# Second pass of a graph layer: row-major sums, one-hots as the loaded operand, and returned rows in two rounded parts

## The chip, the cores and the metric

The kernel runs on one core of one Trainium2 chip. The metric is the device time of one execution in microseconds. TensorE is PE in the profile (its weight loads are PEld), VectorE is DVE, ScalarE is ACT, GpSimd is POOL and SyncE, which issues transfers, is SP.

## What is computed

One layer over 3125 nodes with 256 channels and 50,000 edges, which are sorted by target `dst`. The part that the change touches is the pair of weighted sums over edges and the gates that read them:

```python
feat_in = h @ W_in + b_in
feat_out = h @ W_out + b_out
a_in = jax.ops.segment_sum(feat_in[src] * iw[:, None], dst, num_segments=N)
a_out = jax.ops.segment_sum(feat_out[dst] * ow[:, None], src, num_segments=N)
a = jnp.concatenate((a_in, a_out), axis=1)
xi = a @ W_x2i + b_x2i
hh = h @ W_h2h
...
input_gate = jax.nn.sigmoid(i_i + h_i)
new_gate = jnp.tanh(i_n + h_n)
h = new_gate + input_gate * (h - new_gate)
```

Beside it stands an attention-like mixing part, and behind it a feed-forward part with four experts. All of it is in 32-bit floats.

## The kernel before

The 3125 rows are 25 tiles of 128 (`NB`), in 5 stretches of 5 tiles (`NG`, `GN` = 640 rows). The 50,000 edges are 98 groups of 512 (`NQ`, `QE`), each of 4 columns of 128 (`QC`). An **entry** is a pair of one group and one tile that the group touches; each direction has 123 of them (`ENT`), listed at run time in `entry_tab`. Since many low-numbered nodes are targets, the "in" entries begin with about one group per entry and end with several tiles per two groups: by the drawn `dst`, entry 39 (counted from 0) is group 36, entry 79 group 67 and entry 91 group 76.

**First pass.** For each entry PE multiplies a tile of node rows by a weighted one-hot (L1207), ACT stages the result (L848), and POOL scatters the rows by source with indirect DMAs (L674). The dense parts of the layer (DVE L1557 to L1692 among them) are interleaved here.

**Second pass**, a loop over 123 **slots** (`slot_plan`). Slot i does "in" entry i, and one or two "out" entries beside it (4 per 3 slots), so all 123 out entries are done after slot 91; slots 92 to 122 carry 40 gate products (`gate_part`) instead. Its parts:

- POOL gathers the source rows with 4 indirect DMAs per group (L686), 392 in all, into a ring of 4 groups in `XROW` (`GATH`). It says that a group has landed (`s_gl`) from inside the next group, and waits until the ring's slot has been read.
- ACT picks the edge columns (L879, L880), multiplies the gathered rows by the edge weight (L889, four activations of 128x256 into `GW_ROWS`), and picks the keys of the out entries (L895).
- DVE builds a one-hot of 128x512 for the in entry (L1716, `OHW`) and for the out entry (L1723, `OHC`).
- PE multiplies: rows are the loaded operand, the one-hot is streamed, 8 products of 128 columns per entry (L1236 in, L1245 out). The sum comes out with channels on partitions.
- DVE adds it to `AGG_in` (L1737) or `AGG_out` (L1746). SP loads the out rows (L544) into a ring of four (`CROW`).

An engine runs its instructions in program order. In a slot DVE does: one-hot of in entry i+1, sum of in entry i, and for each out entry c: one-hot of c+1, sum of c.

**Tail.** For each of 5 stretches PE does 8 gate products (L1002), transposes and the feed-forward products; ACT and DVE work between them (L1757 on).

Of the kernel before, what the change touches and what calls it, by code (L numbers as in the profile page):

```python
# [4 lines left out]
N, C, E = 3125, 256, 50000  # L5
P = 128
NB = -(-N // P)
# [3 lines left out]
GB = 5  # L11
# [81 lines left out]

def slot_plan():
# [3 lines left out]
    for s in range(ENT):  # L98
        upto = min(ENT, (4 * s + 6) // 3)
        products = 0  # L100
        if upto == ENT and done == ENT:
            left = ENT - s
            products = -(-(8 * NG - made) // left)
        slots.append((range(done, upto), range(made, made + products)))
        done, made = upto, made + products
    assert done == ENT and made == 8 * NG
# [3 lines left out]
def gps_layer(nc, x, src, dst, ew_in, ew_out, gamma, beta, W_in, b_in, W_out, b_out, W_x2i, b_x2i,  # L110
              W_h2h, Wqkv, Wproj, bproj, ln_g, ln_b, Wg1, bg1, Wg2, bg2, sW1, sb1, sW2, sb2, sW3,
              sb3, eW1, eb1, eW2, eb2, eW3, eb3, gW, gb, out):
    f32, i32, bf16 = mybir.dt.float32, mybir.dt.int32, mybir.dt.bfloat16
# [4 lines left out]
    with ctx:  # L118
# [18 lines left out]
        F1 = sb("AGG_out", [P, NB * KC * (P + 1)])  # L137
        RING = sb("rings", [P, 8208])
        DEN = sb("dense", [P, 5120])
# [35 lines left out]
        AIN = cut(F0, 0, KC, NP)  # L175
        VROW = cut(F1, 0, NB, KC, P + 1)
        AOUT = cut(F1, 0, KC, NP)
# [3 lines left out]
        YSUM = [AOUT[:, 0], AOUT[:, 1], OG[:, 0], OG[:, 1]]  # L181
# [8 lines left out]
        OHC = [cut(RING, o, QC, P) for o in (2 * QE, 3 * QE)]  # L190
# [161 lines left out]
        s_gs = sem("gathered_rows_weighted")  # L352
        s_b2 = sem("in_sums_multiplied")
        s_b2a = sem("in_sums_added")
        s_crow = [sem(f"rows_back{k}") for k in range(4)]
# [212 lines left out]
        def _(gp):  # L568
# [137 lines left out]
        def _(act):  # L706
# [152 lines left out]

            def gate_part(n):  # L860

                g, q = divmod(n, 8)
# [9 lines left out]
                act.activation(YSUM[m][:, g * GN + h * HN:g * GN + (h + 1) * HN], bank[b][:, 0:HN], ACT.Copy).then_inc(free[b], 1)  # L872

            for i, (outs, parts) in enumerate(slot_plan()):
# [1018 lines left out]
```

## Time and profile before

| | before |
|---|---|
| median of 3 runs | 1426.46 us (1415.36 to 1428.99) |
| profiled execution, its own time | 1427.47 us |
| its span | 1425.7 us |
| instructions | 28192 |
| PE busy | 1224.7 us (86%), PEld 1011.4 us (71%) |
| POOL busy | 848.4 us (60%), 870 instructions |
| DVE busy | 650.1 us (46%) |
| ACT busy | 567.1 us (40%) |
| mean granted TensorE clock | 0.942 |

The program has three stretches in time: preparation and first pass up to about 608 us, second pass to about 1166 us, tail to the end. Shares over the whole span mix them, so the second pass is read by itself. A row's busy time counts execution only; waiting for a semaphore stands as idle time before an instruction, with the name of what ended it. The time of an indirect DMA on POOL is that of its issue, not of its transfer.

### The profile page before, as it was taken

How to read it: one execution, taken by the hardware profiler on the slowest of the kernel's cores; microseconds unless marked ns; L12 is line 12 of the kernel's file. 1: busy time of each engine (PE TensorE's matmuls, PEld its weight loads, DVE VectorE, ACT ScalarE, POOL GpSimd, SP SyncE). 2: the span in 40 equal slices, each digit the busy share in tenths (PEclk: the TensorE clock that was granted, in tenths of full speed). 3: DMA queues.
4: the chain of work that ended last, by engine and by line, in shares of the span. 5: the costliest groups of instructions: out<-in, count | busy, mean ns of one | idle time of the engine just before them, and what ended most of it. 6: DMA issues, size and time to landing. Idle time of an engine off the chain costs nothing.

```text
span 1425.7 us, 28192 instructions
## 1 busy us (share of the span) xinstructions
PE 1224.7 (86%) x7237; PEld 1011.4 (71%) x7237; DVE 650.1 (46%) x1479; ACT 567.1 (40%) x1490; POOL 848.4 (60%) x870
## 2 busy tenths in 40 slices
PE   2466779888889999558898999899999998999977
PEld 1344557666677777357898999899988876666755
DVE  5874323332535433424454555555533335453432
ACT  6222334333522333233444445555555553224312
POOL 4677777777767765677777777777776711100100
PEclk9986899999999999879999999999999999999979
DMA  6465576666769996567777878788843300100100
GB/s 185 135 208 185 196 228 222 213 220 225 231 200 366 303 289 226 177 217 234 248 243 229 253 247 266 246 259 260 259 145 93 105 13 19 37 28 10 38 19 17
DMA packets 120356, 259.98 MB, mean 182 GB/s; under 512 B 22402, under 2 KB 46856, under 8 KB 120200
## 3 DMA queue, kind: packets, MB, share of 16 engines
q1 hardware_dynamic: 81256, 153.84, 34.9%
q0 software_dynamic: 37632, 103.01, 21.7%
q8 instruction: 66, 1.08, 0.3%
q10 hardware_dynamic: 1312, 1.31, 0.3%
q14 instruction: 90, 0.74, 0.2%
HBM read 196.36 MB, written 61.74 MB: 181 GB/s over the span
## 4 chain that ended last, share of the span: by engine, by line
PE 51%; POOL 18%; issue 15%; DMA 6%; DVE 4%; ACT 3%; ACTq 2%; POOLq 2%; DVEq 0%; SPq 0%
PE low_banks L1207 13%; PE bank L1002 12%; POOL XROW L686 12%; PE low_banks L1236 6%; POOL rows_by_source L674 6%; PE low_banks L1002 6%; DMA XROW<-xn_rows,source_rows 4%; PE low_banks L1245 3%; PE bank L1097 3%; ACT rings L889 2%; PE bank L1160 2%; DMA rows_by_source<-rings,places_by_source 2%; POOLq L660 1%; ACTq L409 1%; DVE AGG_in L1389 1%
## 5 line engine op out<-in xcount | busy, mean ns | idle before, releaser
L674 POOL DMA_INDIRECT rows_by_source<-rings,places_by_source x392 | 404.7, 1032 | 157.1 <-issue 115.5
L686 POOL DMA_INDIRECT XROW<-xn_rows,source_rows x392 | 395.7, 1010 | 138.7 <-issue 106.5
L1207 PE MATMUL low_banks<-XROW,rings 128*128 x984 | 277.7, 431 | 67.5 <-ACT rings L850 35.6
L889 ACT ACTIVATE rings<-XROW,small 128x256 f32 x492 | 209.7, 496 | 257.0 <-POOLq L690 185.2
L1236 PE MATMUL low_banks<-rings 128*128 128x128 f32 x1968 | 245.9, 279 | 48.8 <-ACT rings L889 48.7
L1236 PEld LDWEIGHTS low_banks<-rings 128*128 128x128 f32 x1968 | 235.7, 195 | 58.0 <-issue 53.2
L848 ACT ACTIVATE rings<-low_banks x123 | 125.6, 1021 | 362.3 <-PE low_banks L1207 265.2
L1207 PEld LDWEIGHTS low_banks<-XROW,rings 128*128 128x128 f32 x984 | 198.2, 212 | 99.7 <-issue 71.7
L1245 PE MATMUL low_banks<-rings 128*128 128x128 f32 x1968 | 237.0, 277 | 0.0
L1245 PEld LDWEIGHTS low_banks<-rings 128*128 128x128 f32 x1968 | 229.5, 194 | 0.2 <-issue 0.2
L1487 DVE SCALAR_TENSOR_TENSOR rings<-rings,target_no 128x512 f32<-128x512 f32 x123 | 91.3, 744 | 130.6 <-PE low_banks L1207 125.2
L1723 DVE TENSOR_TENSOR rings<-ramp,small 128x512 f32<-128x512 f32 x123 | 84.6, 688 | 81.4 <-ACT small L895 81.3
L1737 DVE TENSOR_TENSOR AGG_in<-AGG_in,low_banks 128x256 f32 x123 | 51.8, 421 | 131.5 <-PE low_banks L1236 131.4
L1716 DVE TENSOR_TENSOR rings<-ramp,small 128x512 f32<-128x512 f32 x123 | 85.2, 693 | 6.5 <-ACT small L880 6.4
L1746 DVE TENSOR_TENSOR AGG_out<-AGG_out,low_banks 128x256 f32 x123 | 51.8, 421 | 73.0 <-PE low_banks L1245 66.4
L698 POOL TENSOR_TENSOR small<-small 128x5 f32<-128x5 f32 x4 | 4.7, 1174 | 119.9 <-DVE small L1807 119.9
L1002 PE MATMUL bank<-XH,dense 128*128 128x320 f32 x208 | 62.2, 433 | 0.0
L1056 PEld LDWEIGHTS low_banks<-zero_bf 1*128 1x128 bf16 x246 | 14.5, 94 | 65.2 <-issue 58.3
L1002 PEld LDWEIGHTS bank<-XH,dense 128*128 128x128 f32 x208 | 39.6, 190 | 13.6
L701 POOL TENSOR_TENSOR XH<-XH,rings 128x640 f32<-128x640 f32 x10 | 15.2, 1540 | 55.5 <-ACT rings L948 55.5
L1097 PE MATMUL bank<-dense,XH 128*128 128x256 f32 x200 | 47.8, 387 | 0.0
L1097 PEld LDWEIGHTS bank<-dense,XH 128*128 128x128 f32 x200 | 38.9, 195 | 6.7 <-issue 1.3
(326 smaller groups left out, 1374.0 us busy)
## 6 DMA issues: line engine op xcount, KB each, us to landing
rings<-rows_by_source SPq DMA_DIRECT2D x123, 514.0 KB
rings<-edges_by_target SPq DMA_DIRECT2D x123, 512.0 KB, 5.2
rows_by_source<-rings,places_by_source POOLq DMA_INDIRECT x392, 4.4
XROW<-xn_rows,source_rows POOLq DMA_INDIRECT x392
xn_rows<-XROW SPq DMA_DIRECT2D x5, 640.0 KB, 8.9
x_plus_mix_rows<-AGG_in SPq DMA_DIRECT2D x5, 640.0 KB, 8.6
x_again<-x_plus_mix_rows SPq DMA_DIRECT2D x5, 640.0 KB, 4.4
AGG_in<-in_x SPq DMA_DIRECT2D x4, 640.0 KB, 8.1
```

The source lines that it names most:

```text
L674: gp.indirect_dma_start(row_dram[:, :], On(ap=ADDR[:, k:k + 1], axis=0), GST[q % 4][:, j, :], None).then_inc(s_sc[q % 4], 16)
L686: gp.indirect_dma_start(GATH[q % 4][:, j, :], None, xn_dram[:, :], On(ap=SRCI[:, k:k + 1], axis=0)).then_inc(s_ga[q % 4], 16)
L848: act.activation(rows[:, :, 1:C], ps[:, :, 1:C], ACT.Copy)
L889: last = act.activation(GW_ROWS[i % 2][:, j, :], GATHF[:, ds(at, C)], ACT.Copy, scale=RELW[:, i % 4, j:j + 1])
L1002: last = mm(ps[0:parts, 0:cols], w, m, start=n == 0, stop=n == len(pairs) - 1)
L1097: last = mm(ps[:, (j % 2) * C:(j % 2 + 1) * C], XH[:, k, n:n + P], Wq[:, k, first_col:first_col + C], start=k == 0, stop=k == KC - 1)
L1207: last = mm(low[:, ds((slot + (j * C + 1)).with_bounds(min_val=j * C + 1, max_val=1025 + j * C), C - 1)], OHT[i % 2][:, j * P:(j + 1) * P] ...
L1236: last = mm(bank[i % 2][:, k * P:(k + 1) * P], GW_ROWS[i % 2][:, j, k * P:(k + 1) * P], OHW[i % 2][:, j, :], start=j == 0, stop=j == QC - 1)
L1245: last = mm(bank[2 + c % 2][:, k * P:(k + 1) * P], CROW[c % 4][:, j, k * P:(k + 1) * P], OHC[c % 2][:, j, :], start=j == 0, stop=j == QC - 1)
L1487: v.scalar_tensor_tensor(OHT[i % 2], BC[i % 3][:, 0, :], target_no[:, i:i + 1], BC[i % 3][:, 1, :], ALU.is_equal, ALU.mult).then_inc(s_oht, 1)
L1716: v.tensor_tensor(OHW[i % 2], ramp[:, :].unsqueeze(1).to_broadcast([P, QC, P]), REL[:, i % 4, :].unsqueeze(2).to_broadcast([P, QC, P]), AL ...
L1723: v.tensor_tensor(OHC[i % 2], ramp[:, :].unsqueeze(1).to_broadcast([P, QC, P]), KEYC[:, i % 4, :].unsqueeze(2).to_broadcast([P, QC, P]), A ...
```

## The change

Three things are changed in the second pass. **Orientation:** the one-hot is now the loaded operand and 256 columns of rows are streamed, so the sums come out with nodes on partitions; "in" reads the gathered rows straight from the ring and has the edge weight in the one-hot (four TENSOR_SCALAR of 128x128 with two scalar operands each, is_equal and multiply). **Out rows in two parts:** ACT writes each returned row rounded to the type float32r (`CTOP`), DVE subtracts it from the row and writes the rest, also rounded, in place (`CREST`), and PE multiplies both by the same one-hot, 8 products of 256 columns in float32r. **Turning back:** the gate products want channels on partitions, so 5 stretches of each sum are transposed on PE and copied back by ACT: for "out" as 15 more parts in slots 92 to 122, for "in" in the tail. POOL waits for the in product (`s_b2`) instead of the weighting by ACT (`s_gs`).

```diff
...
+def part_list():
+
+    def turns(g):
+        return [("turn", g, w) for w in range(3)]
+
+    parts = turns(0)
+    for g in range(NG):
+        parts += turns(g + 1) if g + 1 < NG else []
+        parts += [("gate", g, q) for q in range(8)]
+    return parts
+
+
+PARTS = part_list()
...
+            products = -(-(len(PARTS) - made) // left)
...
+        AIN_ROWS = cut(F0, 0, NB, C)
+        AIN = [cut(F0, g * GB * C, KC, GN) for g in range(NG)]
         VROW = cut(F1, 0, NB, KC, P + 1)
-        AOUT = cut(F1, 0, KC, NP)
+        AOUT_ROWS = cut(F1, 0, NB, C)
+        AOUT = [cut(F1, g * GB * C, KC, GN) for g in range(NG)]
...
-        GW_ROWS = [cut(RING, o, QC, C) for o in (4 * QE, 6 * QE)]
+        OHC = [cut(RINGR, o, QC, P) for o in (2 * QE, 3 * QE)]
+
+        CTOP = [cut(RINGR, o, QC, C) for o in (4 * QE, 6 * QE)]
         CROW = [cut(RING, 4096 + s * GST_N, QC, GW) for s in range(4)]
+        CREST = [cut(RINGR, 4096 + s * GST_N, QC, GW) for s in range(4)]
...
-                slot = (g & 3) * (QC * C)
-                if i >= 2:
-                    act.wait_ge(s_b2, i - 1)
-                act.wait_ge(s_pick, i + 1)
-                act.wait_ge(s_gl, g + 1)
-                apart(act)
-                for j in range(QC):
-                    at = (slot + j * C).with_bounds(min_val=j * C, max_val=3 * QC * C + j * C)
-                    last = act.activation(GW_ROWS[i % 2][:, j, :], GATHF[:, ds(at, C)], ACT.Copy, scale=RELW[:, i % 4, j:j + 1])
-                last.then_inc(s_gs, 1)
...
+                    if c >= 2:
+                        act.wait_ge(s_cm, c - 1)
+                    act.activation(CTOP[c % 2], CROW[c % 4][:, :, 0:C], ACT.Copy).then_inc(s_top, 1)
...
-                pe.wait_ge(s_gs, i + 1)
-                for k in range(KC):
-                    for j in range(QC):
-                        last = mm(bank[i % 2][:, k * P:(k + 1) * P], GW_ROWS[i % 2][:, j, k * P:(k + 1) * P], OHW[i % 2][:, j, :],
-                                  start=j == 0, stop=j == QC - 1)
+                pe.wait_ge(s_gl, g + 1)
+                apart(pe)
+                for j in range(QC):
+                    at = (slot + j * C).with_bounds(min_val=j * C, max_val=3 * QC * C + j * C)
+                    last = mm(bank[i % 2][:, 0:C], OHW[i % 2][:, j, :], GATHF[:, ds(at, C)], start=j == 0, stop=j == QC - 1)
                 last.then_inc(s_b2, 1)
                 for c in outs:
                     if c >= 2:
                         pe.wait_ge(s_ca, c - 1)
-                    pe.wait_ge(s_ohc, c + 1)
-                    for k in range(KC):
-                        for j in range(QC):
-                            last = mm(bank[2 + c % 2][:, k * P:(k + 1) * P], CROW[c % 4][:, j, k * P:(k + 1) * P], OHC[c % 2][:, j, :],
-                                      start=j == 0, stop=j == QC - 1)
+                    pe.wait_ge(s_rest, c + 1)
+                    for j in range(QC):
+                        mm(bank[2 + c % 2][:, 0:C], OHC[c % 2][:, j, :], CTOP[c % 2][:, j, :], start=j == 0, stop=False)
+                        last = mm(bank[2 + c % 2][:, 0:C], OHC[c % 2][:, j, :], CREST[c % 4][:, j, 0:C],
+                                  start=False, stop=j == QC - 1)
...
+            turned_in = [turns_in(0), turns_in(1)]
             gates(0)
             for g in range(NG):
                 pe.wait_ge(s_mix, (g + 1) * KC)
@@ -1274,6 +1334,8 @@
                     last.then_inc(full[b], 1)
                 if g < NG - 1:
                     gates(g + 1)
+                if g + 2 < NG:
+                    turned_in.append(turns_in(g + 2))
...
-                v.tensor_tensor(OHW[i % 2], ramp[:, :].unsqueeze(1).to_broadcast([P, QC, P]),
-                                REL[:, i % 4, :].unsqueeze(2).to_broadcast([P, QC, P]), ALU.is_equal).then_inc(s_ohw, 1)
+                for j in range(QC):
+                    last = v.tensor_scalar(OHW[i % 2][:, j, :], ramp[:, :], REL[:, i % 4, j:j + 1], RELW[:, i % 4, j:j + 1],
+                                           ALU.is_equal, ALU.mult)
+                last.then_inc(s_ohw, 1)
 
             def onehots_out(i):
                 dve.wait_ge(s_key, i + 1)
@@ -1722,6 +1786,8 @@
                     dve.wait_ge(s_cm, i - 1)
                 v.tensor_tensor(OHC[i % 2], ramp[:, :].unsqueeze(1).to_broadcast([P, QC, P]),
                                 KEYC[:, i % 4, :].unsqueeze(2).to_broadcast([P, QC, P]), ALU.is_equal).then_inc(s_ohc, 1)
+                dve.wait_ge(s_top, i + 1)
+                v.tensor_tensor(CREST[i % 4][:, :, 0:C], CROW[i % 4][:, :, 0:C], CTOP[i % 2].bitcast(f32), ALU.subtract).then_inc(s_rest, 1)
...
-                    gp.wait_ge(s_gs, group_entries(q - 4))
+                    gp.wait_ge(s_b2, group_entries(q - 4))
```

DVE in the second pass, before: one slot with one out entry, from the sum of an out entry (L1746) to the one-hot of the in entry after next (L1716). `low_banks` are the accumulators.

```order
710 L1746 TENSOR_TENSOR AGG_out<-AGG_out,low_banks 128x2x128
711 L1716 TENSOR_TENSOR rings<-ramp,small 128x512 [waits in_sums_multiplied,edge_columns_picked]
712 L409 TENSOR_LOAD entry_tab
713 L409 ISA x2
714 L1737 REGISTER_ALU [waits in_sums_added,in_sums_multiplied]
715 L1737 ISA
716 L1737 TENSOR_TENSOR AGG_in<-AGG_in,low_banks 128x2x128
717 L1723 TENSOR_TENSOR rings<-ramp,small 128x512 [waits out_sums_multiplied,source_keys_picked]
```

The same place after the change; `rounded_rings` is the same memory as `rings` seen as float32r, and the second TENSOR_TENSOR on it (L1790) is the subtraction.

```order
639 L1779 TENSOR_SCALAR rings<-ramp,small 128x128 [waits in_sums_multiplied,edge_columns_picked]
640 L1779 TENSOR_SCALAR rings<-ramp,small 128x128 x3
641 L435 TENSOR_LOAD entry_tab
642 L435 ISA x2
643 L1803 REGISTER_ALU [waits in_sums_added,in_sums_multiplied]
644 L1803 ISA
645 L1803 TENSOR_TENSOR AGG_in<-AGG_in,low_banks 128x256
646 L1787 TENSOR_TENSOR rounded_rings<-ramp,small 128x512 [waits out_sums_multiplied,source_keys_picked]
647 L1790 TENSOR_TENSOR rounded_rings<-rings,rounded_rings 128x4x256 [waits upper_parts_ready]
```

One instruction of 128x512 has become four of 128x128, and behind each out one-hot stands one more instruction of 128x1024 that also waits for ACT.

PE after the change, one slot with one out entry: the in product waits for the gathered group itself, and the out products alternate between the upper (L1300) and the lower part (L1301).

```order
2626 L1289 ISA [waits weighted_onehot_ready]
2627 L1293 REGISTER_ALU [waits groups_gathered]
2628 L1293 ISA
2629 L1293 MATMUL low_banks<-XROW,rings 128x256
2630 L1293 ISA
2631 L1293 MATMUL low_banks<-XROW,rings 128x256
2632 L1293 ISA
2633 L1293 MATMUL low_banks<-XROW,rings 128x256
2634 L1293 ISA
2635 L1293 MATMUL low_banks<-XROW,rings 128x256
2636 L1300 MATMUL low_banks<-rounded_rings 128x256 [waits lower_parts_ready,out_sums_added]
2637 L1301 MATMUL low_banks<-rounded_rings 128x256
```

Before, the same slot was 8 products of 128 columns on L1236 and 8 on L1245, with no register instructions between them.

## Rows read from the trace of the kernel before

**Rows 1.** Busy time of each engine by stretch (windows): us, busy and count, clock, DMA share

```profile
608.50:816.00 207.50, 173.41 (x1474) 170.37 (x1475) 97.19 (x184) 90.23 (x294) 152.00 (x156) 0.95 0.76 239
816.00:1045.10 229.10, 221.61 (x1956) 220.47 (x1956) 126.55 (x244) 121.32 (x387) 171.83 (x165) 0.99 0.80 255
1045.10:1165.00 119.90, 119.90 (x745) 101.45 (x744) 41.69 (x83) 64.90 (x194) 72.03 (x74) 1.00 0.29 83
1165.00:1425.70 260.70, 236.24 (x1001) 165.78 (x1000) 108.16 (x356) 76.43 (x150) 21.09 (x15) 0.91 0.07 23
```

**Rows 2.** Chain that ended last, 800 to 1060 us: start, us, what

```profile
939.75 3.65 DMA XROW<-xn_rows,source_rows
...
946.19 1.42 POOL XROW L686
...
974.55 2.02 PE low_banks L1236 x16
```

**Rows 3.** Groups by line, 608 to 1165 us: count, busy us, mean ns, idle before

```profile
L686 POOL DMA_INDIRECT XROW<-xn_rows,source_rows x392 | 395.7, 1010 | 138.7 <-issue 106.5 <-ACT rings L889 17.5 <-DMA XROW<-xn_rows,source_rows 14.7
...
L889 ACT ACTIVATE rings<-XROW,small 128x256 f32 x492 | 209.7, 496 | 257.0 <-POOLq L690 185.2 <-PE low_banks L1236 61.4 <-ACT small L880 10.4
...
L1746 DVE TENSOR_TENSOR AGG_out<-AGG_out,low_banks 128x256 f32 x123 | 51.8, 421 | 73.0 <-PE low_banks L1245 66.4 <-issue 6.6
```

**Rows 4.** Windows of line L686 alone, slots 0 to 91: us, POOL busy (count)

```profile
608.50:1045.10 436.60, 323.70 (x319) 0.97 0.78 247
```

**Rows 5.** Windows of line L1737 alone: DVE busy and count of in sums

```profile
608.50:816.30 207.80, 16.49 (x40) 0.95 0.76 239
608.50:1045.20 436.70, 38.43 (x92) 0.97 0.78 247
```

**Rows 6.** Timeline, 874 to 884 us, POOL then DVE: start us, us, line

```profile
875.41 1.38 POOL L686 DMA_INDIRECT XROW<-xn_rows,source_rows  x1 [0.30 <-issue]
877.10 0.94 POOL L686 DMA_INDIRECT XROW<-xn_rows,source_rows  x1 [0.30 <-issue]
878.34 0.95 POOL L686 DMA_INDIRECT XROW<-xn_rows,source_rows  x1 [0.30 <-issue]
...
875.29 0.68 DVE L1716 TENSOR_TENSOR rings<-ramp,small 128x512 f32<-128x512 f32 x1
```

**Rows 7.** Timeline, 380 to 391 us, POOL then DVE, first pass

```profile
380.64 2.25 POOL L674 DMA_INDIRECT rows_by_source<-rings,places_by_source  x1 [0.30 <-issue]
...
390.79 0.96 POOL L674 DMA_INDIRECT rows_by_source<-rings,places_by_source  x1 [0.30 <-issue]
...
380.56 1.49 DVE L1607 TENSOR_TENSOR AGG_in<-AGG_in,KMAX 128x1280 f32<-128x1280 f32 x1
```

**Rows 8.** Timeline, 464 to 469 us, POOL then DVE, first pass

```profile
465.33 0.96 POOL L674 DMA_INDIRECT rows_by_source<-rings,places_by_source  x1 [0.30 <-issue]
...
464.71 1.15 DVE L1648 TENSOR_SCALAR XH<-XH,small 128x640 f32<-128x640 f32 x2
```

**Rows 9.** Groups by line and form, DVE, whole span: busy us, mean ns

```profile
L1607 DVE TENSOR_TENSOR AGG_in<-AGG_in,KMAX 128x1280 f32<-128x1280 f32 x5 | 7.3, 1487 | 0.1
...
L1598 DVE TENSOR_SCALAR CTX<-ident,small 128x128 f32<-128x128 f32 x2 | 0.5, 284 | 0.1
```

**Rows 10.** Timeline of the tail, 1184 to 1192 us, all engines

```profile
1185.97 1.71 DVE L1814 TENSOR_SCALAR rings<-rings,small 128x256 f32<-128x256 f32 x5
...
1190.56 1.25 PE L1011 MATMUL bank<-ident,rings 128*128 128x128 f32 x10
...
1191.19 1.09 ACT L922 ACTIVATE rings<-bank 128x512 f32<-128x512 f32 x2 [14.52 <-PE bank L1011]
```

**Rows 11.** Line L848: duration ns min/median/max of the staging copy of 1020 elements

```profile
L848 ACT ACTIVATE rings<-low_banks x123: 1011/1021/1027, 51.7 to 601.8; - x123
```

**Rows 12.** Chain that ended last, 600 to 1170 us: gate products, and products of one entry

```profile
980.15 1.79 PE low_banks L1236 x16
...
1048.41 2.15 PE low_banks L1002 x8
```

More of the change, by code:

```diff
@@ L102, in slot_plan @@
             left = ENT - s
-            products = -(-(8 * NG - made) // left)
+            products = -(-(len(PARTS) - made) // left)
         slots.append((range(done, upto), range(made, made + products)))
         done, made = upto, made + products
-    assert done == ENT and made == 8 * NG
+    assert done == ENT and made == len(PARTS)
     return slots
@@ L858, in part_bank, with after_turns @@
                 return 8 - PART_BANKS + n % PART_BANKS
+            def after_turns(banks, n):
+                act.wait_ge(s_full[banks[2]], n)
             def gate_part(n):
-                g, q = divmod(n, 8)
+                kind, g, q = PARTS[n]
+                if kind == "turn":
+                    b = part_bank(n)
+                    if q == 0:
+                        last = part_bank(n + 2)
+                        after_turns([b, part_bank(n + 1), last], full[last].n + 1)
+                    full[b].want(act)
+                    if q < 2:
+                        act.activation(AOUT[g][:, q, 0:GN - P], bank[b][:, 0:GN - P], ACT.Copy).then_inc(free[b], 1)
+                    else:
+                        act.activation(AOUT[g][:, :, GN - P:GN], bank[b][:, 0:KC * P].rearrange("p (k n) -> p k n", k=KC),
+                                       ACT.Copy).then_inc(free[b], 1)
+                    return
                 m, h = divmod((q + 4) % 8, 2)
@@ L871, in gate_part @@
                 full[b].want(act)
-                act.activation(YSUM[m][:, g * GN + h * HN:g * GN + (h + 1) * HN], bank[b][:, 0:HN], ACT.Copy).then_inc(free[b], 1)
-            for i, (outs, parts) in enumerate(slot_plan()):
+                act.activation(ysum(m, g)[:, h * HN:(h + 1) * HN], bank[b][:, 0:HN], ACT.Copy).then_inc(free[b], 1)
+            plan_2 = slot_plan()
+            for i, (outs, _) in enumerate(plan_2):
                 g = group_of(entry(act, 0, i))
@@ L896, in _ @@
                                    bias=entry_off[1][:, c:c + 1]).then_inc(s_key, 1)
-                for n in range(max(parts.start - PART_BANKS, 0), parts.stop - PART_BANKS):
+                    if c >= 2:
+                        act.wait_ge(s_cm, c - 1)
+                    act.activation(CTOP[c % 2], CROW[c % 4][:, :, 0:C], ACT.Copy).then_inc(s_top, 1)
+                for n in plan_2[i - 4][1] if i >= 4 else ():
                     gate_part(n)
-            for n in range(8 * NG - PART_BANKS, 8 * NG):
-                gate_part(n)
+            for _, parts in plan_2[ENT - 4:]:
+                for n in parts:
+                    gate_part(n)
             for b in range(8 - PART_BANKS, 8):
@@ L948, in gates, with columns_in @@
                         act.activation(GNN[:, m - 2, :], y, ACT.Tanh, bias=bx[:, m:m + 1]).then_inc(s_gates, 1)
+            def columns_in(g):
+                banks = [(turn_no[0] + k) % 8 for k in range(3)]
+                after_turns(banks, full[banks[2]].n + 1)
+                columns(AIN[g])
             act.wait_ge(s_wc, 1)
+            columns_in(0)
+            columns_in(1)
             gates(0, noted(8))
@@ L1259, in _, with turns_in @@
             jobs[0], state["low"], state["n"] = 0, 0, 8
+            def turns_in(g):
+                return [transposes(lambda j: AIN_ROWS[:, g * GB + j, :], which) for which in range(3)]
             def gates(g):
+                taken(turned_in[g])
                 for q in range(8):
                     m, h = GATE_ORDER[q // 2], q % 2
-                    seg = slice(g * GN + h * HN, g * GN + (h + 1) * HN)
-                    product(HN, [(WC[0][:, k, m * P:(m + 1) * P], AIN[:, k, seg]) for k in range(KC)])
+                    product(HN, [(WC[0][:, k, m * P:(m + 1) * P], AIN[g][:, k, h * HN:(h + 1) * HN]) for k in range(KC)])
+            turned_in = [turns_in(0), turns_in(1)]
             gates(0)
@@ L1735, in _ @@
                     dve.wait_ge(s_b2a, i)
-                o = AIN[:, :, ds(at0, P)]
-                v.tensor_tensor(o, o, bank[i % 2][:, 0:KC * P].rearrange("p (k n) -> p k n", k=KC), ALU.add).then_inc(s_b2a, 1)
+                o = F0[:, ds(at0, C)]
+                v.tensor_tensor(o, o, bank[i % 2][:, 0:C], ALU.add).then_inc(s_b2a, 1)
                 for c in outs:
```

47 lines of the change are left out of this document (30 added, 17 removed).

## Prediction, made blind

> **What bounds the kernel now.** I read the windows first [rows 1]. In slots 0 to 91 (608.5 to 1045.1 us) PE is busy 84% and then 97%, POOL 73% and 75%. In slots 92 to 122 PE is busy for all 119.9 us at full clock. In the tail it is busy 91% (236.24 of 260.7 us). So PE looks like the bound of the whole second pass. The chain of waits says otherwise for slots 0 to 91 [rows 2]: up to about 974 us it runs over gathers on POOL and their landing, and only the last 70 us lie on PE. Counting says the same. POOL started its first gather at 608.9 us. The 40th in sum (entry 39, group 36) was added at 816.3 us [rows 5], when POOL had issued 155 gathers; the group itself needs 4 x 37, and three more are issued before POOL reports it, so PE and DVE are 4 gathers behind, which is landing, product and add. At the 92nd (entry 91, group 76: 311 needed) 319 had been issued, 8 instead of 4 behind [rows 4, 5]. PE's own lateness is thus some 4 gathers, 5 us in 436. **What a change is worth in slots 0 to 91 is read from POOL's pace.**
>
> That pace is (1045.1 - 608.9)/319 = 1.367 us per gather, while an undisturbed one follows the last after 0.95 + 0.30 = 1.25 us [rows 6]. The rest has two parts. Idle time beyond 0.30 (waits for landing and for ACT) is small: in the whole pass 17.5 and 14.7 us of waits, most of which hold the 0.30 too [rows 3]. The other part is longer gathers: 323.7 - 319 x 0.946 = 21.9 us [rows 4], with 0.946 the median. 73 gathers lasted over 0.99 us, and every one of them began while DVE was inside L1716 or L1723, the two one-hots with both inputs in SBUF. One of them: DVE starts 0.68 us of L1716 at 875.29, POOL starts at 875.41 and takes 1.38 us in place of 0.95 [rows 6]. The gather seems to be held until 0.13 us before the DVE instruction ends (875.97 - 0.13 - 875.41 = 0.43). The same rule fits a longer instruction [rows 7]: L1607 of 1.49 us began 0.08 us ahead of an indirect DMA, which took 2.25 us where 0.96 + (1.49 - 0.08 - 0.13) = 2.24 is worked out. So an instruction of length L with two SBUF inputs holds any gather that would start in a window W = L - 0.13, for W/2 on average. In sum: 215 such instructions in slots 0 to 91, W = 0.556, W²/2 = 0.155, gives 33.2 us² over 436 us, or 0.076 us for each of 319 gathers, 24 us. The trace has 21.9 [rows 4].
>
> **The change, part by part.**
>
> *Slots 0 to 91, PE.* The in product has 8 instructions of 256 columns in place of 16 of 128. 320 columns take 2.15/8 = 0.269 us [rows 12], so 256 take 0.215, and the entry 1.72 in place of 1.79 [rows 12]. No row shows float32r. An f32 product is split into two instructions, and each streams 256 columns in 0.215 us. Bounds for the 8 products of an out entry: one instruction each at one column per cycle of 2.4 GHz (0.86 us); one each at the f32 pace of an instruction (1.72); two each (3.44). By these PE needs 2.9, 4.0 or 6.3 us per slot, before 4.2. I take the first; the second would change nothing, as both lie under POOL's pace of about 4.7 per slot. PE has only 5 us to give back here. If its clock falls in the gaps to a mean of 0.8, it needs 3.6 us, still hidden.
>
> *ACT.* L889 goes (1.7 us per slot, of 209.7 in all [rows 3]); a copy of 1024 elements per out entry comes, 1.02 us by L848 [rows 11], about 1.4 per slot. ACT keeps slack.
>
> *DVE.* One one-hot of 0.69 becomes four TENSOR_SCALAR of 128x128. One with a single scalar operand takes 0.284 [rows 9]; five of 256 elements with two operands take 1.71, one after another 0.33 each [rows 10]. Between these I take 0.26 each, 1.03 per slot. New is the subtraction, 128x1024, both inputs in SBUF. From 0.69 for 512 and 1.487 for 1280 elements [rows 6, 9] comes 0.69 + 512 x 1.04 ns = 1.22 us. As instructions overlap by 0.09, a slot costs DVE 1.03 + 0.34 + 4/3 x (0.60 + 1.13 + 0.34) = 4.1 us; without overlap 4.9. Before it was 2.6. 92 slots need 380 to 450 us: DVE stays just under what follows.
>
> *POOL.* Its instructions are the same, but what holds them is not. L1716 was one of the two holders and goes (TENSOR_SCALAR has one tensor input; of two with 640 elements the second was under way when the DMA at 465.33 began, and that took its usual 0.96 [rows 8]). The subtraction comes: W = 1.09, W²/2 = 0.594. In sum 123 x (0.155 + 0.594) = 92.1 us². With 316 gathers at the 92nd in sum (311 + 4 to 5) and 1.299 us each without the holding ((436.2 - 21.9)/319), the time T of the stretch obeys T = 410.5 + 316 x 92.1/T, so T = 472. **That is +36 us on 436.2**, 1.49 us per gather. Bounds: with nothing for the subtraction T = 424 (-12). From above: if every out entry held a gather for its full 1.09 us, 410.5 + 123 x (1.09 + 0.08) = 554 (+118); six such L674 starts from 380.64 to 390.79 are 2.03 us apart [rows 7], so POOL and long DVE instructions can lock together.
>
> The page "SBUF — State Buffer" of the Trainium skill (section "Who interferes with whom") says that tensor_tensor with two SBUF inputs takes only the shared read interface and so does not stall descriptor generation, while tensor_scalar in its two-port mode can. By that rule the subtraction is free for POOL and the four TENSOR_SCALAR are not. The trace disagrees with the first half [rows 6, 7] and with the second [rows 8].
>
> *Slots 92 to 122.* PE bounds them (119.9 of 119.9). The in products save 31 x 0.07 = 2 us. The 15 turns are 50 transposes, 10 in 1.25 us less 0.17 of overlap [rows 10], 1.1 us per stretch: +5.5. POOL needs 76 more gathers at 1.3, 99 us, and is no bound, but has no lead at the start, where slots 92 to 94 hold only turns: +1. ACT's copies hide behind PE. **+4 us.**
>
> *Tail.* Two stretches of turns ahead of the first gates: the first lies behind the last gate product, then PE turns the second while ACT copies, three copies of about 0.55 [rows 10] plus handovers: +3. Three more stretches of 1.1 us on a PE that is 91% busy: +3. If that cover is gone nothing more is late, as each gate product only waits for copies made a stretch earlier. **+6 us.**
>
> Sum: 36 + 4 + 6 = +46 on the profiled execution's 1427.5, which is 1 us over the median of 1426.5: about 1473.
>
> **Rivals.**
> 1. *The subtraction holds no gather.* Against it stand all 73 long gathers. T = 424, and 1427.5 - 12 + 10 = 1425, no change. (This is the case of the Trainium skill's page "SBUF — State Buffer", cited above.)
> 2. *PE's relief is what counts* (faster). It decides if POOL's extra beyond 1.254 comes from PE reading late and not from DVE: 316 x 1.254 = 396, -40 + 10 = 1398. It needs DVE at 4.1 us or less per slot (396/92 = 4.3). DMA share of 0.80 leaves room. Against it: POOL waited only 17.5 us for ACT.
> 3. *DVE becomes the bound* at 4.9 us per slot, with few gathers held: 450, +14 + 10 = 1451. Same sign, smaller.
> 4. *Locking or slow float32r.* POOL and the subtraction lock as they did once [rows 7] (up to +118 + 10 = 1555), or float32r runs like f32: 1.72 + 4/3 x 3.44 = 6.3 us per slot, 580 us, 1581.
>
> **How the numbers follow.** The forecast with its spread 1.40 to 1.58 us per gather (442 to 499, 1443 to 1500) 0.58; rival 1 0.16; rival 2 0.12; rival 3 0.06; rival 4 0.08. The range 1418 to 1508 leaves out rival 2 and most of rival 4. One per cent is 14 us, about what this measurement can tell from no change. Faster (under 1412) 0.13; within 1% 0.19; slower (over 1441) 0.68.
>
> **What would show it.** Right: gathers last 1.1 us or more on average (mean of L686 over the pass 1.010 before), each long one begun inside the subtraction or the out one-hot; the 92nd in sum some 36 us later; PE busy under 75% there, and slots 92 to 122 again filled by PE. Wrong: L686 at its old mean; DVE without idle time; PE still full in slots 0 to 91; a subtraction far from 1.22 us.

## The result, and the profile after

| | before | after |
|---|---|---|
| median | 1422.18 us (4 runs) | 1475.66 us (4 runs, 1467.46 to 1484.43) |
| ratio of the times | | 1.0387, 95% interval 1.0339 to 1.0436 |
| profiled execution, its span | 1425.7 us | 1477.8 us |
| first in sum to the 92nd (slots 0 to 91) | 624.5 to 1045.1: 420.6 us | 624.6 to 1084.1: 459.6 us |
| 92nd to last in sum (slots 92 to 122) | 119.6 us | 122.6 us |
| last in sum to the end | 261.0 us | 271.1 us |

The change costs 3.9%. Forecast were 1473 us and +36, +4 and +6 us in the three stretches; the profiled executions show +39, +3 and +10. Where one number of a stretch is compared below, it runs from the first in sum to the 92nd, since the first pass alone shifts the start by some 10 us between executions.

Busy time by stretch after the change (windows; PE, PEld, DVE, ACT, POOL with counts, then clock and DMA share), the counterpart of [rows 1]:

```profile
608.50:831.90 223.40, 152.82 (x744) 129.88 (x744) 167.38 (x358) 80.04 (x189) 175.48 (x156) 0.87 0.72 224
831.90:1084.20 252.30, 195.72 (x972) 167.34 (x972) 219.03 (x472) 104.05 (x249) 202.10 (x165) 0.89 0.74 229
1084.20:1207.20 123.00, 123.00 (x541) 97.56 (x541) 55.34 (x173) 21.41 (x83) 70.89 (x75) 1.00 0.28 82
1207.20:1477.80 270.60, 241.86 (x1051) 170.06 (x1049) 108.71 (x355) 82.96 (x165) 21.12 (x15) 0.91 0.07 22
```

PE was relieved as intended: 348.5 us busy in slots 0 to 91 in place of 395.0, and for a part of that at a lower clock (0.87 and 0.89). The stretch got longer all the same. DVE went from 223.7 us to 386.4, and POOL from 323.8 to 377.6, though POOL issues the same gathers.

Line L712, the gather, alone in slots 0 to 91 (windows), the counterpart of [rows 4]:

```profile
608.50:1084.15 475.65, 375.83 (x318) 0.88 0.73 227
```

And the groups by line of the second pass, the counterpart of [rows 3]:

```profile
L712 POOL DMA_INDIRECT XROW<-xn_rows,source_rows x392 | 446.8, 1140 | 129.8 <-issue 113.0 <-PE low_banks L1293 12.0 <-DMA XROW<-xn_rows,source_rows 4.9
...
L1790 DVE TENSOR_TENSOR rounded_rings<-rings,rounded_rings 128x1024 fp32r<-128x1024 f32 x123 | 149.9, 1219 | 0.3 <-ACT rounded_rings L932 0.3
L1779 DVE TENSOR_SCALAR rings<-ramp,small 128x128 f32<-128x128 f32 x488 | 137.2, 357 | 1.5 <-ACT small L923 1.5
```

A gather takes 1.140 us on average (1.010 before), with an unchanged median of 0.95. Over the median they lost 74.0 us in slots 0 to 91, before 21.8. In the whole pass 119 gathers were over it by more than 0.045 us: 85 began inside the subtraction (L1790), 20 inside the out one-hot (L1787) and 14 inside the four TENSOR_SCALAR (L1779), these by about 0.1 us each. The hold of each of the 85 ended 0.11 to 0.13 us before the end of the subtraction. The timeline shows how, POOL first, then DVE:

```profile
938.09 1.77 POOL L712 DMA_INDIRECT XROW<-xn_rows,source_rows  x1 [0.30 <-issue]
...
937.83 1.21 DVE L1790 TENSOR_TENSOR rounded_rings<-rings,rounded_rings 128x1024 fp32r<-128x1024 f32 x1
```

The subtraction had run for 0.26 us when the gather began, and 1.21 - 0.26 - 0.13 = 0.82 us is what the gather took more than 0.95.

### The profile page after: what moved, and what is told of

The parts are those of the page before. It is cut to its first block, busy times and chain, and to the rows that moved or that the text cites. A ratio compares the mean times of both kernels' runs of the same rounds, so it can differ in the third digit from the quotient of the medians.

```text
span 1477.8 us, 24764 instructions
## 1 busy us (share of the span) xinstructions
PE 1185.6 (80%) x5369; PEld 916.1 (62%) x5369; DVE 827.5 (56%) x1971; ACT 503.0 (34%) x1151; POOL 901.0 (61%) x870
## 4 chain that ended last, share of the span: by engine, by line
PE 44%; POOL 20%; issue 17%; DMA 8%; DVE 5%; POOLq 3%; ACT 1%; ACTq 1%; DVEq 1%; SPq 0%
POOL XROW L712 13%; PE bank L1049 12%; PE low_banks L1254 10%; POOL rows_by_source L700 7%; PE low_banks L1293 5%; PE low_banks L1049 5%; DMA XROW<-xn_rows,source_rows 4%; DMA rows_by_source<-rings,places_by_source 4%; POOLq L686 2%; PE bank L1144 2%; PE bank L1207 1%; PE low_banks L1344 1%; DVE AGG_in L1451 1%; PE bank L1058 1%; DVE rounded_rings L1790 1%
## 5 line engine op out<-in xcount | busy, mean ns | idle before, releaser
L712 POOL DMA_INDIRECT XROW<-xn_rows,source_rows x392 | 446.8, 1140 | 129.8 <-issue 113.0
L1293 PE MATMUL low_banks<-XROW,rings 128*128 x984 | 277.4, 432 | 74.2 <-POOLq L716 66.6
L1254 PE MATMUL low_banks<-XROW,rings 128*128 x984 | 276.0, 429 | 71.8 <-ACT rings L876 35.4
L1293 PEld LDWEIGHTS low_banks<-XROW,rings 128*128 128x128 f32 x984 | 204.7, 217 | 118.7 <-issue 86.6
L1254 PEld LDWEIGHTS low_banks<-XROW,rings 128*128 128x128 f32 x984 | 196.7, 210 | 103.7 <-issue 76.3
L932 ACT ACTIVATE rounded_rings<-rings 128x1024 fp32r<-128x1024 f32 x123 | 130.0, 1057 | 267.3 <-PE low_banks L1301 267.3
L1300 PE MATMUL low_banks<-rounded_rings 128*128 128x256 f32 x492 | 150.4, 335 | 58.2 <-DVE rounded_rings L1790 58.2
L1790 DVE TENSOR_TENSOR rounded_rings<-rings,rounded_rings 128x1024 fp32r<-128x1024 f32 x123 | 149.9, 1219 | 0.3 <-ACT rounded_rings L932 0.3
L1300 PEld LDWEIGHTS low_banks<-rounded_rings 128*128 128x128 f32 x492 | 100.8, 205 | 71.7 <-issue 67.0
L1779 DVE TENSOR_SCALAR rings<-ramp,small 128x128 f32<-128x128 f32 x492 | 138.3, 357 | 9.7 <-ACT small L923 9.7
L1301 PE MATMUL low_banks<-rounded_rings 128*128 128x256 f32 x492 | 130.9, 295 | 0.0
L1301 PEld LDWEIGHTS low_banks<-rounded_rings 128*128 128x128 f32 x492 | 100.7, 205 | 2.3
L1787 DVE TENSOR_TENSOR rounded_rings<-ramp,small 128x512 fp32r<-128x512 f32 x123 | 83.9, 682 | 10.7 <-ACT small L928 10.6
L1049 PE MATMUL bank<-XH,dense 128*128 128x320 f32 x220 | 65.9, 432 | 0.0
```

What stands on the lines that cost most here:

```text
L712: gp.indirect_dma_start(GATH[q % 4][:, j, :], None, xn_dram[:, :], On(ap=SRCI[:, k:k + 1], axis=0)).then_inc(s_ga[q % 4], 16)
L932: act.activation(CTOP[c % 2], CROW[c % 4][:, :, 0:C], ACT.Copy).then_inc(s_top, 1)
L1049: last = mm(ps[0:parts, 0:cols], w, m, start=n == 0, stop=n == len(pairs) - 1)
L1254: last = mm(low[:, ds((slot + (j * C + 1)).with_bounds(min_val=j * C + 1, max_val=1025 + j * C), C - 1)], OHT[i % 2][:, j * P:(j + 1) * P] ...
L1293: last = mm(bank[i % 2][:, 0:C], OHW[i % 2][:, j, :], GATHF[:, ds(at, C)], start=j == 0, stop=j == QC - 1)
L1300: mm(bank[2 + c % 2][:, 0:C], OHC[c % 2][:, j, :], CTOP[c % 2][:, j, :], start=j == 0, stop=False)
```

## Experiments

Each kernel is the one after the change, or the one before it, with the edit shown. Differences are read in the trace of its profiled execution.

### Who holds the gathers

**One input of the subtraction in PSUM** (256 columns of an idle accumulator, read four times). The lower parts hold other numbers here.

```diff
-v.tensor_tensor(CREST[i % 4][:, :, 0:C], CROW[i % 4][:, :, 0:C], CTOP[i % 2].bitcast(f32), ALU.subtract)
+v.tensor_tensor(CREST[i % 4][:, :, 0:C], CROW[i % 4][:, :, 0:C], bank[4][:, 0:C].unsqueeze(1).to_broadcast([P, QC, C]), ALU.subtract)
```

> The changed kernel with one edit: the subtraction takes its second input from an idle accumulator bank instead of the upper parts in SBUF (so the lower parts hold other numbers). Length and place on VectorE stay about the same (1.22 us), only one input lies in SBUF. Theory H (a VectorE instruction with two SBUF inputs holds a gather that wants to start): the gathers' extra time over the median in slots 0 to 91 falls from 74 us to about 25, the 92nd in sum comes some 45 us earlier (near 1040 us of the span), total about 1433. Rival D (what slows the pass is how full VectorE is, or the longer chain of rounding and subtracting, whatever it reads): nothing changes, 1476 within 8 us.

Measured: 1444.43 us (ratio to before 1.0161, interval 1.0123 to 1.0199). The instruction is as long as before, but a gather that begins inside it isn't held. In slots 0 to 91, 79 gathers began inside L1790, and none of them took over 0.97 us. One of them, from the timeline of this kernel, POOL and DVE:

```profile
945.64 0.95 POOL L712 DMA_INDIRECT XROW<-xn_rows,source_rows  x1 [0.30 <-issue]
...
945.35 1.21 DVE L1790 TENSOR_TENSOR rounded_rings<-rings,bank 128x1024 fp32r<-128x1024 f32 x1
```

It began 0.29 us into the subtraction, nearly as the one above that took 1.77 us. Another place of the same timeline shows what is left:

```profile
939.98 1.11 DVE L1779 TENSOR_SCALAR rings<-ramp,small 128x128 f32<-128x128 f32 x4
...
940.47 0.94 POOL L712 DMA_INDIRECT XROW<-xn_rows,source_rows  x1 [1.05 <-PE low_banks L1293]
```

Extra gather time fell from 74.0 to 14.4 us, the stretch from 459.6 to 429.6 us. So 30 of its 39 us are the hold. The rest shows in the last row, which is a gather in its 0.94 us while TENSOR_SCALAR runs, but begun 1.05 us late: POOL now waits for the in product, 38.7 us in the pass where it was 12.0. The in product waits for its one-hot, which stands on DVE behind the out work, and DVE is busy for 381.5 of these 429.6 us. The chain that ended last agrees: between 700 and 1030 us the gathers (L712) are 40.7% of it after the change and 5.5% here, where the in products (L1293) are 23.2% and the subtraction 12.5%. Theory H had this kernel at 1433; it is 11 us slower, and that part is of the kind that rival D had named.

**Half of the subtraction.**

```diff
-v.tensor_tensor(CREST[i % 4][:, :, 0:C], CROW[i % 4][:, :, 0:C], CTOP[i % 2].bitcast(f32), ALU.subtract)
+v.tensor_tensor(CREST[i % 4][:, 0:2, 0:C], CROW[i % 4][:, 0:2, 0:C], CTOP[i % 2][:, 0:2].bitcast(f32), ALU.subtract)
...
+                        if j < 2:
+                            mm(bank[2 + c % 2][:, 0:C], OHC[c % 2][:, j, :], CREST[c % 4][:, j, 0:C], start=False, stop=False)
```

The products of the other two lower parts are left out with it.

> The changed kernel with the subtraction on two of the four columns (128x512), and the lower product of those two alone (half of the lower parts is left out of the sums). Theory H, with the window W = L - 0.13 squared: L falls from 1.22 to 0.69, W*W/2 from 0.594 to 0.155 per out entry, so three quarters of its holding goes for half of the work: stretch of slots 0 to 91 shorter by about 33 us, total near 1443. If the holding were proportional to the time of the instruction, it would be 22 us. Rival D: shorter by little or nothing, since VectorE still waits in this pass.

Measured: 1437.50 us in one run; the stretch 427.1 us, 32 shorter (expected 33), extra gather time 41.9 us. The extra time of the gathers that began inside the subtraction went from 68.6 to 18.1 us, to 0.26 of it; the square of the window goes to 0.26, the length to 0.56. But the gathers that began inside the out one-hot lost 22.4 us in place of 4.8, for 12 of them were held through both instructions, which stand back to back; in the profiled execution after the change none was. One of these, POOL then DVE:

```profile
657.11 1.94 POOL L712 DMA_INDIRECT XROW<-xn_rows,source_rows  x1 [0.30 <-issue]
...
656.95 0.68 DVE L1787 TENSOR_TENSOR rounded_rings<-ramp,small 128x512 fp32r<-128x512 f32 x1
657.55 0.68 DVE L1790 TENSOR_TENSOR rounded_rings<-rings,rounded_rings 128x512 fp32r<-128x512 f32 x1
```

DVE's work is shorter here too, and the 32 us of the stretch are not divided between the two by this run.

**The converse: the kernel before with such a subtraction added**, of the returned rows from themselves, its result unused. SyncE's loads for the tail, which use the same memory, wait until the out sums are done; this wait isn't shown below.

```diff
+                if i >= 1:
+                    dve.wait_ge(s_ohc, i)
+                v.tensor_tensor(XLT[:, 0:QC * C].rearrange("p (j c) -> p j c", j=QC), CROW[i % 4][:, :, 0:C], CROW[i % 4][:, :, 0:C],
+                                ALU.subtract)
                 v.tensor_tensor(OHC[i % 2], ramp[:, :].unsqueeze(1).to_broadcast([P, QC, P]),
```

> The kernel before with one instruction more per out entry: ahead of the out one-hot VectorE subtracts 128x1024 of the returned rows from themselves (two inputs in SBUF, 1.22 us) into memory that nothing reads until the tail. TensorE, ScalarE and GpSimd have the same instructions as before. Theory H: the hold windows add up to 215 x 0.155 + 123 x 0.594 = 106 square us; the gathers' extra time rises from 22 to some 70 us, and the 92nd in sum comes 40 to 48 us later than before's 1045, total near 1468. Rival P (TensorE, busy 84 to 97% here, is what the stretch waits for, and VectorE has idle time to spare): within 10 us of 1422.

Measured: 1474.33 us in one run, span 1472.6. The gathers in slots 0 to 91 and POOL's group in the pass:

```profile
608.50:1091.80 483.30, 383.40 (x319) 0.98 0.72 222
```

```profile
L687 POOL DMA_INDIRECT XROW<-xn_rows,source_rows x392 | 456.0, 1163 | 124.9 <-issue 104.2 <-ACT rings L890 10.7 <-DMA XROW<-xn_rows,source_rows 10.0
```

One instruction per out entry, on an engine that was busy half of the time, gives the whole loss of the change: the 92nd in sum is 46.6 us later than before. Over half of the gathers were held, so their extra time is counted over the 0.948 us of an undisturbed one: 81 us. Nothing changed on PE, and PE, 90% busy here before, was not what the stretch waited for. By itself this run doesn't tell the hold from the added work on DVE; the kernel with one input in PSUM does.

**The subtraction in four pieces**, with no wait between them; a second kernel has the two indented lines with `link` as well, by which each piece waits for the end of the one ahead.

```diff
-v.tensor_tensor(CREST[i % 4][:, :, 0:C], CROW[i % 4][:, :, 0:C], CTOP[i % 2].bitcast(f32), ALU.subtract).then_inc(s_rest, 1)
+for j in range(QC):
+    last = v.tensor_tensor(CREST[i % 4][:, j, 0:C], CROW[i % 4][:, j, 0:C], CTOP[i % 2][:, j].bitcast(f32), ALU.subtract)
+    if j < QC - 1:
+        link(last)
+last.then_inc(s_rest, 1)
```

> The changed kernel with the subtraction as four instructions of 128x256 in place of one of 128x1024: same numbers, same inputs, 0.2 us more VectorE time per out entry. Theory H, if a held gather gets in between two VectorE instructions: W = 0.42 - 0.13 = 0.29, so 4 x 0.042 = 0.17 in place of 0.594 per out entry; stretch shorter by about 33 us, total near 1443. If a held gather has to wait for the whole run of instructions: no change. Rival D (VectorE's fullness): a few us slower, near 1480.

Measured: 1482.39 us (1.0437, interval 1.0394 to 1.0480). In the timeline, POOL then DVE:

```profile
673.78 2.10 POOL L712 DMA_INDIRECT XROW<-xn_rows,source_rows  x1 [0.30 <-issue]
...
673.64 1.42 DVE L1791 TENSOR_TENSOR rounded_rings<-rings,rounded_rings 128x256 fp32r<-128x256 f32 x4
```

The gather began 0.14 us into the run of four and was held for 2.10 - 0.95 = 1.15 us, which is 1.42 - 0.14 - 0.13: through all four. The stretch is 471.4 us, 12 longer than in one piece. The branch in which a gather gets in between two pieces was wrong for most: of 92 gathers that were held from the first or second piece on, 69 were held to the end of the run and 23 to the end of the piece in which they had begun. The window is mostly that of the run. What decides between the two isn't shown.

> The changed kernel with the subtraction in four pieces of 128x256, each waiting for the end of the one ahead of it (in the run of four without waits a gather that began in it was held for the whole run of 1.42 us). Theory H with release at a pause: no gather is held longer than one piece, 0.42 - 0.13 = 0.29 us; extra gather time falls from 85 to about 30 us. VectorE needs some 0.1 us more per piece and may bound the stretch: total 1450 to 1490. If pauses don't release a gather, holds stay at up to 1.3 us and the total is 1490 or more.

Measured: 1537.10 us in one run. The pause does release a gather. POOL, then DVE:

```profile
627.87 1.17 POOL L712 DMA_INDIRECT XROW<-xn_rows,source_rows  x1 [0.30 <-issue]
...
627.79 1.80 DVE L1791 TENSOR_TENSOR rounded_rings<-rings,rounded_rings 128x256 fp32r<-128x256 f32 x4
```

Held for 0.22 us in a run of 1.80, and no gather that began inside the pieces was held for over 0.28. Extra time of the gathers, over 0.949 us, fell to 57.7 us and not to the 30 expected: 47 us of it are gathers that began inside the out one-hot, and 55 of those 79 were held to the end of the first piece. One of them began at 641.28 us and took 1.64 us; the one-hot had begun at 641.08, the first piece at 641.68. Between the one-hot and the first piece DVE has a semaphore wait as well (for ACT's copy), but the semaphore had been raised, so that there was no pause. It is the pause that releases, not the wait in the program.

The stretch is 519.6 us. The run takes 1.80 us, and a second cost came with the waits. DVE stands idle for 0.5 us ahead of every out sum:

```profile
DVE AGG_out L1816 <- issue: 60.5, 122, 0.8
```

The instructions that read the sum's place from `entry_tab` (L435) start when the last piece is already under way (629.18 us, for the run above), since the waits hold back all that stands behind them; after the change this idle time was 0.2 us in all. Busy and idle together DVE's own order fills the stretch (446.2 us busy, 60.5 ahead of the out sums, 12.9 in the pauses), and POOL waits 90.9 us for in products. I expected 1450 to 1490 and had DVE's price too low. A full DVE is a bound of its own, further along the same road.

### What else could have been it

**Without the products of the lower parts** (they are made, but left out of the sums).

```diff
-                        mm(bank[2 + c % 2][:, 0:C], OHC[c % 2][:, j, :], CTOP[c % 2][:, j, :], start=j == 0, stop=False)
-                        last = mm(bank[2 + c % 2][:, 0:C], OHC[c % 2][:, j, :], CREST[c % 4][:, j, 0:C],
-                                  start=False, stop=j == QC - 1)
+                        last = mm(bank[2 + c % 2][:, 0:C], OHC[c % 2][:, j, :], CTOP[c % 2][:, j, :], start=j == 0, stop=j == QC - 1)
```

> The changed kernel without the products of the lower parts (the lower parts are still made, but left out of the sums): TensorE loses 4 of 8 products per out entry, some 0.48 us each time, 59 us of work. Theory H: TensorE isn't what slots 0 to 91 wait for; within 5 us of 1476. Rival P (the rounded products or the falling clock of TensorE bound the stretch): 20 to 50 us faster.

Measured: 1477.97 us in one run, the stretch 460.3 us. Taking 4 of 8 out products from PE changes the stretch by under 1 us.

**Turned, but without the two parts**: f32 products, no rounding, no subtraction.

```diff
-                    act.activation(CTOP[c % 2], CROW[c % 4][:, :, 0:C], ACT.Copy).then_inc(s_top, 1)
...
-                v.tensor_tensor(CREST[i % 4][:, :, 0:C], CROW[i % 4][:, :, 0:C], CTOP[i % 2].bitcast(f32), ALU.subtract).then_inc(s_rest, 1)
...
+                        last = mm(bank[2 + c % 2][:, 0:C], OHC[c % 2][:, j, :], CROW[c % 4][:, j, 0:C],
+                                  start=j == 0, stop=j == QC - 1)
```

> The changed kernel with the returned rows multiplied as they are, in 32-bit floats: no rounding copy by ScalarE, no subtraction by VectorE, 4 products per out entry. What is left of the change is the orientation, the weighted one-hot, the direct read of the gathered rows and the turns. Theory H: only the out one-hot holds gathers (123 x 0.155), so slots 0 to 91 last about 425 us (before 436, changed 475), the last slots and the tail keep their +3 and +10: total near 1425. Rival O (the orientation, with register addresses and the gather waited for on TensorE, costs the pass its time): 1460 or more.

Measured: 1430.85 us (1.0059, interval 1.0032 to 1.0087); the stretch 419.1 us, extra gather time 18.7. The orientation costs nothing in slots 0 to 91 (420.6 before, though one of the two holders is gone too); what is left of its cost is 4 us in slots 92 to 122 and 10 us in the tail, where the turns are.

**Without the in turns of the tail** (the in half of the gates reads misplaced numbers): the edits remove the calls of `turns_in` and `columns_in` and what counts them.

```diff
-            columns_in(0)
-            columns_in(1)
...
-            turned_in = [turns_in(0), turns_in(1)]
```

> The changed kernel without the turns of the in sums in the tail (the gate products of the tail read the row-major sums as if they had been turned, so the in half of the gates is computed from misplaced numbers; that part is left out). The tail from the last in sum on was 261 us before and 271 us changed. If the turns and their place in the order are the whole difference, it is 261 us within 1, and the total near 1466, with slots 0 to 122 unchanged. If half of it comes from elsewhere (the clock, the row-major layout), it stays at 265 or more.

Measured: 1462.88 us in one run; from the last in sum to the end 256.4 us, in place of 271.1. That is also 5 us under the 261.0 of before, where 261 within 1 was expected. The window of the tail shows why:

```profile
1205.00:1461.10 256.10, 231.25 (x1002) 162.02 (x1000) 108.62 (x356) 76.44 (x150) 21.08 (x15) 0.93 0.07 23
```

PE has the instructions of before (1002, before 1001), but is busy for 231.25 us in place of 236.24, at a mean granted clock of 0.93 in place of 0.91. The turned kernels show both clocks as well: after the change PE is busy for 241.86 us at 0.91, and in the kernel without the lower products, whose tail is the same, for 236.90 us at 0.93. So these 5 us go with the clock and not with the turns. At 0.93 it takes 256.1 us without the turns and 265.7 with them; at 0.91 it is 260.7 before and 270.6 after the change. At either clock the turns are worth 10 us, and they explain the tail.

### Kernels that keep the hold away

**Turned, f32, out one-hot by TENSOR_SCALAR**: the previous turned kernel with

```diff
-                v.tensor_tensor(OHC[i % 2], ramp[:, :].unsqueeze(1).to_broadcast([P, QC, P]),
-                                KEYC[:, i % 4, :].unsqueeze(2).to_broadcast([P, QC, P]), ALU.is_equal).then_inc(s_ohc, 1)
+                for j in range(QC):
+                    last = v.tensor_scalar(OHC[i % 2][:, j, :], ramp[:, :], KEYC[:, i % 4, j:j + 1], None, ALU.is_equal)
+                last.then_inc(s_ohc, 1)
```

> The turned kernel with 32-bit out products, no rounding and no subtraction, and in addition the out one-hot as four TENSOR_SCALAR, so that no instruction of slots 0 to 91 has two inputs in SBUF. Theory H: the 56 gathers that the out one-hot still held go, 17 us of extra gather time; slots 0 to 91 some 8 to 15 us shorter than with the one-hot as it was (1042 to about 1030), total near 1420. Rival (GpSimd's pace is set by landing and ring waits by now): no change from 1431.

Measured: 1422.72 us (1.0016, interval 0.9992 to 1.0041); the stretch 408.8 us in place of 419.1, extra gather time 1.6.

**The kernel before, both one-hots by TENSOR_SCALAR**: the same edit for the out one-hot, and for the in one-hot with `REL`.

> The kernel before, with both one-hots made by four TENSOR_SCALAR of 128x128 each (one tensor input) instead of one TENSOR_TENSOR of 128x512 (two inputs in SBUF). Same numbers, some 0.2 us more VectorE time per one-hot. Theory H: no instruction with two SBUF inputs is left in this pass; the 22 us of extra gather time go, TensorE (4.18 us per slot) then bounds the later slots: slots 0 to 91 some 12 to 18 us shorter, total near 1408. Rival: two-port VectorE instructions hold gathers as the two-input ones do; then no gain or a loss.

Measured: 1414.67 us (0.9939, interval 0.9907 to 0.9971), in the profiled execution span 1412.2 us. The gathers have their median as their mean: 302.28 us for 319 of them. Busy time of all engines up to the 40th in sum and from there to the 92nd:

```profile
617.80:807.40 189.60, 170.30 (x1460) 167.28 (x1460) 114.04 (x456) 87.90 (x287) 136.85 (x145) 0.99 0.78 244
807.40:1031.10 223.70, 221.65 (x1955) 221.12 (x1954) 151.31 (x611) 123.28 (x386) 159.20 (x168) 0.99 0.83 263
```

Extra gather time is 0.5 us. The stretch is 413.3 us, 7 shorter, not 12 to 18: in the second of the rows PE is busy 221.65 of 223.7 us, so the gain ends there. Against the turned kernel above, also without holds, the old orientation takes 413.3 us in place of 408.8.

**The same, with out entries moved forward** to where PE still idles (19 of 190 us in the first row).

```diff
-        upto = min(ENT, (4 * s + 6) // 3)
+        upto = min(ENT, (3 * s + 4) // 2)
```

> The kernel before with both one-hots by TENSOR_SCALAR, and the out entries spread 3 to 2 slots instead of 4 to 3, so they end with slot 81. With the holds gone, TensorE was busy 170 of 190 us up to the 40th in sum (gathers bound it there) and 222 of 224 after it. Theory: out entries moved forward fill the early gaps; TensorE idles some 15 us less over the pass, total near 1402 (with the first ratio 1414.7). Rival: the transfers (DMA share 0.78 and 0.83) or the in-order wait for a gather ahead of the out entries eat it: within 4 us of 1414.7.

Measured: 1403.14 us (0.9872, interval 0.9831 to 0.9912), the fastest kernel of this study. From the first to the last in sum it takes 526.8 us in its profiled execution, against 532.9 with the first ratio and 540.2 before. That is 6 us of the 11.5 between the two medians; the other 5 I can't place, as the median is over 6 runs of 1397 to 1413.

## Why the prediction was right, and where not

- **What bounds slots 0 to 91.** It named POOL's pace and not PE, against PE's busy share of 84 to 97%. Shown from both sides: half of the out products taken from the changed kernel changes nothing, and one DVE instruction per out entry added to the kernel before gives +47 us of span.
- **The mechanism.** An instruction with two SBUF inputs holds a gather until 0.13 us before its end. Shown by moving one input to PSUM, with the instruction's length and place kept. That the hold can run on into the next such instruction wasn't in it; in the changed kernel it hardly mattered, as none of the 20 gathers held by the out one-hot was held on into the subtraction.
- **Its size.** T = 472 us was forecast for 316 gathers; measured are 473.3 us for 318 (610.8 to 1084.1 us). Two terms were off and cancelled, so that it came this close is luck. Extra gather time was put at 61.7 us and is 74.0. As many gathers were held by the subtraction as the formula gives (85, where 318 gathers in 473 us and 123 windows of 1.09 us give 90), but for 0.81 us on average and not 0.55: 69 of the 85 began 0.1 to 0.3 us into it. The formula lets them begin anywhere, but a gather that is released at the end of a subtraction sets the next ones 1.25 and 2.5 us later, and 44 of the 85 were the first or second behind one that the subtraction before had held. And the base of 1.299 us per gather kept the idle time that POOL had before (15 us beyond the usual 0.305); measured is (473.3 - 74.0)/318 = 1.256, with under 1 us of that idle time left, probably since a held gather gives the landing its time.
- **The instructions.** Subtraction: 1.22 us forecast, 1.219 measured. Four TENSOR_SCALAR: 1.03 us, measured 1.11 for a run, one after another 0.26 each. ACT's copy: 1.02, measured 1.057. The in product: 1.72 us; its 8 instructions of 256 columns follow each other at 0.216 us, 1.73 in all. The float32r product: the low bound of 0.107 us was taken, about 0.12 measured (row below). PE busy under 75% was asked for, and 348.5 of 475.7 is 73%.
- **The page of the Trainium skill**, "SBUF — State Buffer", section "Who interferes with whom", infers that tensor_tensor doesn't stall descriptor generation. Here it does, by 69 of the 74 us of extra gather time, when both inputs are in SBUF. The rule beside it, that an instruction with two SBUF inputs contends with a GpSimd instruction that reads SBUF, and one with at most one such input, outside the two-port modes, doesn't, agrees: the gather reads its row numbers from SBUF (`source_rows`), and with one input in PSUM 0 of 79 were held. The prediction named the inference alone. By the same section tensor_scalar can contend in two-port modes; whether the four TENSOR_SCALAR ran in one isn't shown here, and the most that they cost a gather was 0.11 us (in slots 0 to 91, 11 of the 91 that began inside them).
- **Slots 92 to 122.** +4 forecast, +3 measured, PE full (123.00 of 123.00).
- **The tail is the step that failed.** "+6 us" was 10.1. The term mis-sized is PE's: 3.3 us were counted for three stretches of turns and the first two taken as partly hidden, but PE's busy time went from 236.24 to 241.86, 1.1 us for each of the five. PE's idle time grew by 4.3 us on top. From the last in sum to the first gate product it took 1.7 us before and 5.7 now, 1.4 of it in two waits for ACT's first copies. And PE waits for ACT ahead of L1344, where ACT's copies of turned sums stand ahead of the copies that the feed-forward part needs. Four of these five waits, in us, times and longest:

```profile
PE low_banks L1344 <- ACT rings L961: 6.2, 4, 1.8
```

With the fifth it is 7.2 us. The same line (L1282) waited for 4.7 us in five times before the change, so 2.5 us are new, and without the in turns it is 4.7 again. "Nothing more is late" was wrong there: on ACT a copy queued early delays the one behind it.

- **Rivals.** 1 (no hold) fell; 2 (PE's relief) fell. 3 (DVE as the bound) was a part of the truth: it shows once the hold is gone, as 9 of 39 us, and takes over in the kernel with paused pieces. 4 was right in so far as POOL and the subtraction keep step, but that cost 12 us and not up to 118; its slow float32r fell.

## What to carry to other kernels

Where GpSimd's indirect DMAs set the pace, read their durations against their median, and look at what VectorE runs when the long ones begin: the price of an instruction there grows not with its length, but about with the square of its run with two SBUF inputs. A form with one tensor input in SBUF (TENSOR_SCALAR, or an operand in PSUM) can pay although it takes more VectorE time: the two one-hots rewritten so made the kernel before 0.6% faster, and work moved into PE's early gaps brought the whole to 1.3%. The change relieved an engine that was 84 to 97% busy, and the stretch got longer, because another one, at 75%, set when its work arrives.

## What the runs showed of the hardware

Back-to-back VectorE instructions with two SBUF inputs mostly act as one hold (1.15 us in a run of 1.42; 69 of 92 gathers), and a pause between them, here of 0.03 us, ends it (0.22 us in a run of 1.80). A float32r product of 256 columns has about the pace of an f32 instruction of 128: here two of them 0.12 us apart, in the changed kernel.

```profile
903.21 0.28 PE L1301 MATMUL low_banks<-rounded_rings 128*128 128x256 f32 x1
...
903.33 0.28 PE L1300 MATMUL low_banks<-rounded_rings 128*128 128x256 f32 x1
```

From the first start of an entry's 8 products to the last it is 1.01 us (median), where the 16 instructions of the f32 form before take 1.68. The granted clock went down to 0.87 and 0.89 in the stretch in which PE was busy 68% and 78% of the time, against 0.95 and 0.99 before; it was 1.00 again in slots 92 to 122, where PE had no gap.
